# Stream 1's first four attention heads placed by products, in a transformer block on eight cores

**Profiler page.** How to read it: one execution, slowest core, us unless ns; L and a number is a source line. 1 busy time by engine, 2 the same in 40 slices (tenths; PEclk the granted TensorE clock), 3 DMA queues, 4 the chain that set the end, 5 groups by cost and what they waited for, 6 DMA issues and landing times.

```text
span 86.7 us, 1870 instructions; the slowest of 8 cores (84.9 to 86.7 us)
## 1 busy us (share of the span) xinstructions
PE 71.5 (82%) x636; PEld 47.7 (55%) x636; DVE 67.1 (77%) x218; ACT 46.7 (54%) x113; POOL 26.2 (30%) x70
## 2 busy tenths in 40 slices
PE   5948899979956793999999967999999999587550
PEld 3526798958735582845666524654474563255430
DVE  4954899999989896679999755979899444677840
ACT  5034986636231537770487964956687798003310
POOL 7237725730233356302543220020202530005000
PEclk9999999999999999999999999999999999999998
DMA  0953999910000000000004630000000000000011
GB/s 21 145 197 78 218 243 296 397 68 0 0 0 0 11 0 0 0 0 0 4 1 121 168 83 0 0 0 0 8 0 0 0 0 8 0 0 0 0 60 60
DMA packets 3321, 4.74 MB, mean 55 GB/s; under 512 B 240, under 2 KB 2800, under 8 KB 3056
## 3 DMA queue, kind: packets, MB, share of 16 engines
q1 hardware_dynamic: 3312, 4.63, 19.8%
HBM read 3.58 MB, written 0.26 MB: 44 GB/s over the span
## 4 chain that ended last, share of the span: by engine, by line
PE 46%; DVE 21%; issue 8%; ACT 7%; POOL 6%; DMA 4%; SPq 4%; DVEq 0%; POOLq 0%
PE p_o L969 7%; PE p_max L906 5%; DMA stack<-parts 4%; SPq L360 3%; POOL ln_rstd L411 3%; PE p_score L947 2%; PE p_score L941 2%; PE gen L880 2%; PE p_o L880 2%; PE p_score L683 2%; DVE neg_max L1234 2%; ACT parts L493 2%; DVE ln_stats L1015 2%; DVE f_gh L1194 2%; PE gen L770 2%
## 5 line engine op out<-in xcount | busy, mean ns | idle before, releaser
L1234 DVE TENSOR_REDUCE neg_max<-p_max 128x2 f32<-128x512 f32 x32 | 20.3, 684 | 3.9 <-PE p_max L906 3.8
L596 ACT ACTIVATE prob<-p_score 128x512 f32<-128x512 f32 x22 | 12.6, 602 | 5.4 <-PE p_score L947 2.9
L906 PE MATMUL p_max<-stack 64*128 64x256 bf16 x64 | 11.3, 273 | 1.5 <-DMA stack<-parts 1.4
L411 POOL TENSOR_TENSOR ln_rstd<-ln_v,minus_half 128x2 f32<-128x2 f32 x8 | 5.7, 712 | 16.8 <-DVE ln_v L1025 10.5
L969 PE MATMUL p_o<-prob,v_ones 128*32 128x256 f32 x128 | 8.6, 385 | 0.0
L906 PEld LDWEIGHTS p_max<-stack 64*128 64x128 bf16 x64 | 3.8, 94 | 7.1 <-DVE neg_max L1234 3.1
L458 POOL CAST neg_hi<-neg_max 128x8 bf16<-128x8 f32 (+2 forms) x8 | 1.6, 196 | 18.7 <-DVE neg_max L1234 18.7
L941 PE MATMUL p_score<-stack 64*128 64x256 bf16 x44 | 7.2, 272 | 0.0
L947 PE MATMUL p_score<-shift_rows,own 64*128 64x512 bf16 x22 | 7.1, 377 | 0.0
L527 ACT ACTIVATE gated<-gated 128x256 f32<-128x256 f32 x14 | 5.9, 421 | 1.5 <-DVE gated L1075 0.7
L596 ACT ACTIVATE prob<-gen 128x512 f32<-128x512 f32 x10 | 6.0, 600 | 0.1
(11 more groups left out here) (234 smaller groups left out, 180.8 us busy)
## 6 DMA issues: line engine op xcount, KB each, us to landing
select<-in_select SPq DMA_DIRECT2D x1, 1536.0 KB, 12.0
late<-in_late SPq DMA_DIRECT2D x1, 1062.5 KB, 7.6
stack<-parts SPq DMA_DIRECT2D x6, 128.0 KB, 3.0
early<-in_early SPq DMA_DIRECT2D x1, 257.5 KB, 4.0
x_in<-in_x SPq DMA_DIRECT2D x2, 128.0 KB, 3.4
values<-in_values SPq DMA_DIRECT2D x1, 256.0 KB, 4.5
out<-x SPq DMA_DIRECT2D x2, 128.0 KB, 1.9
masks<-in_masks SPq DMA_DIRECT2D x1, 128.0 KB, 3.0
```

Of the source, the lines that this page charges most:

```text
L411: pool.tensor_tensor(m["rstd"][:, :], m["v"][:, :], minus_half[:, :], ALU.pow).then_inc(s["rstd_done"].sem, 1)
L596: act.activation(prob[:, n % BATCH, :, :], p_score[head % 3][:, 0, :].rearrange("p (a t) -> p a t", a=2), ACT.Exp, scale=float(HD) ** -0.5 ...
L906: mm = pe.matmul(p_max[use % 2][:, 0, a * T:(a + 1) * T], q_stack[c][rows, p, a * P:(a + 1) * P], k_stack[c][rows, p, :], start=True, stop ...
L1234: dve.tensor_reduce(neg_max[:, at.c, :, half, n // 2], p_max[use % 2][:, 0, :].rearrange("p (a s) -> p a s", a=TILES), X, ALU.max, negate= ...
```

**Starting point.**

| | before |
|---|---|
| median of 3 runs | 89.73 us (89.12 to 89.92) |
| profiled execution, its own time | 88.49 us |
| its span, slowest core (1) | 86.7 us, cores 84.9 to 86.7 |
| granted TensorE clock by core | 0.989 to 1.000 |
| busy TensorE / VectorE / ScalarE / GpSimd | 71.5 / 67.1 / 46.7 / 26.2 us |
| TensorE, VectorE, ScalarE busy in 37 to 47 us | 9.85, 9.35, 5.32 of 10 us |
| the same in 47 to 57 us | 8.64, 7.33, 7.13 of 10 us |
| the same in 57 to 67 us | 9.85, 8.97, 7.43 of 10 us |
| chain that ended last, shares | TensorE 46%, VectorE 21%, transfer into the stack 4% |

**Reference program.**

```python
q = apply_rope((x @ Wq.T + bq).reshape(B, T, H, D))       # T = 256, H = 16, D = 8
k = apply_rope((x @ Wk.T + bk).reshape(B, T, H, D))
v = (x @ Wv.T + bv).reshape(B, T, H, D)
scores = jnp.einsum('bthd,bshd->bhts', q, k) / np.sqrt(D)
attn = jax.nn.softmax(scores, axis=-1)
out = jnp.einsum('bhts,bshd->bthd', attn, v).reshape(B, T, C) @ Wo.T + bo

x = x + L0_attn_a(layernorm(x)); x = x + L0_ffn(layernorm(x))
x = x + L0_attn_b(layernorm(x)); x = x + L0_ffn(layernorm(x))
```

**Modification.** Stream 1's first two stacks' worth of work is divided: its pairs 0 and 1 (heads 0 to 3) are read from a new buffer `lead`, which step stack0.1 fills by selection products; the pairs 2 to 7 are read from the stack that the six transfers fill as before (they still carry all pairs). The first max of stream 1 waits for the two copies into `lead`, and the fifth head's max (n == 2 * STACKED) for the transfers. The shift rows of both streams share one ring of four buffers instead of eight, with a wait of ScalarE for the scores of stream 0 that read the buffer. The steps' order and the count of warming products (products of zeros that keep TensorE active) change too.

```diff
--- before.py
+++ after.py
@@ -60,36 +60,37 @@
 LATE_SCALED = ("ln2", "ln4")
 ORDER = {
     "sync": """x_load.0 x_load.1 place0.1 place1.1 place3.1 place4.1 place2.1 place5.1 store.0 store.1""",
-    "gpsimd": """ln1_rstd.0 ln1_rstd.1 row_order.1 xo.0 tot1.0 tot2.0 tot4.0 tot8.0 tot16.0 tot32.0 tot1.1 tot2.1 tot4.1 tot8.1 tot16.1
-tot32.1 xo.1 ln2_rstd.0 x1b.0 ln2_rstd.1 ln3_rstd.0 x1b.1 x2o.0 rot_q.0 rest_q.0 lo_q.0 ln3_rstd.1 rot_q.1 shift0.0
-x2o.1 rest_q.1 lo_q.1 shift1.0 shift2.0 shift3.0 shift0.1 shift1.1 shift2.1 shift3.1 ln4_rstd.0 x3b.0 ln4_rstd.1 x3b.1""",
-    "scalar": """ln1_norm.0 ln1_xT.0 ln1_norm.1 tg.0 tk.0 q_out.0 ln1_xT.1 vo_out.0 scale1.0 scale2.0 tk.1 scale4.0 scale8.0 scale16.0
-tg.1 scale32.0 q_out.1 scale64.0 scale1.1 scale2.1 att.0 scale4.1 scale8.1 ln2_xT.0 scale16.1 scale32.1 scale64.1
-f1_exp.0 att.1 x1.0 f1_ghT_out.0 ln2_xT.1 ln3_norm.0 f1_exp.1 ln3_xT.0 x1.1 f1_ghT_out.1 hi_q.0 hi_k.0 mid_q.0 own.0
-mid_k.0 stack0.0 ln3_norm.1 wo_rows.1 ln3_xT.1 stack1.0 stack2.0 hi_q.1 hi_k.1 shift0.0 mid_q.1 mid_k.1 stack3.0
-score0.0 score1.0 shift1.0 score2.0 score3.0 score4.0 score5.0 shift2.0 score6.0 score7.0 score8.0 score9.0 shift3.0
-score10.0 score11.0 score12.0 score13.0 shift0.1 score14.0 score15.0 score0.1 score1.1 score2.1 score3.1 score4.1
-score5.1 shift1.1 score6.1 score7.1 x3.0 shift2.1 score8.1 score9.1 score10.1 ln4_xT.0 shift3.1 score11.1 score12.1
-score13.1 score14.1 score15.1 f2_exp.0 x3.1 ln4_xT.1 f2_exp.1 f2_ghT_out.0 f2_ghT_out.1""",
-    "tensor": """ln1_T.0 zg.0 zk.0 q.0 ln1_T.1 vo.0 lev0.0 zk.1 lev1.0 lev2.0 zg.1 q.1 v.0 lev4.0 lev8.0 lev16.0 lev32.0 lev64.0 lev0.1
-lev1.1 lev128.0 y.0 lev2.1 lev4.1 ln2_T.0 v.1 f1_routed.0 lev8.1 lev16.1 lev32.1 f1_base.0 lev64.1 lev128.1 y.1
-f1_ghT.0 f1_out.0 ln2_T.1 f1_routed.1 f1_base.1 ln3_T.0 bq.0 bqs.0 f1_ghT.1 bk.0 bks.0 bv.0 f1_out.1 stack0.0
-wo_rows.1 stack1.0 ln3_T.1 max0.0 max1.0 bqs.1 max2.0 bq.1 max3.0 bk.1 bks.1 max4.0 max5.0 stack2.0 max6.0 max7.0
-shift0.0 bv.1 max8.0 max9.0 stack3.0 max10.0 max11.0 score0.0 score1.0 shift1.0 score2.0 score3.0 max12.0 max13.0
-score4.0 shift2.0 max14.0 score5.0 score6.0 max15.0 av0.0 max0.1 score7.0 score8.0 max1.1 score9.0 max2.1 shift3.0
-max3.1 score10.0 score11.0 max4.1 score12.0 max5.1 av1.0 max6.1 score13.0 score14.0 max7.1 shift0.1 max8.1 score15.0
-score0.1 max9.1 av2.0 max10.1 score1.1 score2.1 max11.1 av3.0 score3.1 score4.1 score5.1 max12.1 max13.1 shift1.1 wo.0
-score6.1 score7.1 max14.1 av0.1 shift2.1 max15.1 score8.1 score9.1 score10.1 av1.1 shift3.1 ln4_T.0 score11.1
-score12.1 score13.1 f2_routed.0 score14.1 score15.1 av2.1 av3.1 wo.1 ln4_T.1 f2_routed.1 f2_base.1 f2_ghT.0 f2_base.0
-f2_out.0 f2_ghT.1 f2_out.1""",
-    "vector": """ln1_stats.0 ln1_norm.0 ln1_stats.1 ln1_norm.1 g.0 k.0 qm.0 scale1.0 diag.0 scale2.0 keep1.0 scale4.0 k.1 scale8.0
-keep2.0 scale16.0 v_out.0 scale32.0 g.1 scale64.0 keep4.0 qm.1 keep8.0 scale1.1 att.0 scale2.1 diag.1 scale4.1 keep1.1
-ln2_stats.0 scale8.1 keep2.1 scale16.1 v_out.1 scale32.1 f1_max.0 keep4.1 f1_rank.0 keep8.1 scale64.1 att.1 f1_weigh.0
-f1_gh.0 ln2_stats.1 own_rows.0 x2.0 ln3_stats.0 f1_max.1 ln3_norm.0 f1_rank.1 f1_weigh.1 f1_gh.1 rope_q.0 rope_k.0
-rot_k.0 x2.1 rest_k.0 lo_k.0 ln3_stats.1 ln3_norm.1 bv_out.0 max0.0 max1.0 max2.0 rope_q.1 max3.0 rope_k.1 max4.0
-max5.0 rot_k.1 max6.0 max7.0 rest_k.1 max8.0 max9.0 bv_out.1 lo_k.1 max10.0 max11.0 max12.0 max13.0 max14.0 max15.0
-max0.1 max1.1 max2.1 max3.1 max4.1 max5.1 max6.1 max7.1 norm0.0 max8.1 max9.1 max10.1 max11.1 norm1.0 oT.0 max12.1
-max13.1 ln4_stats.0 max14.1 max15.1 norm0.1 f2_max.0 f2_rank.0 norm1.1 oT.1 ln4_stats.1 f2_weigh.0 f2_gh.0 f2_max.1
+    "gpsimd": """ln1_rstd.0 ln1_rstd.1 tot1.0 xo.0 tot2.0 tot1.1 tot2.1 tot4.0 tot8.0 tot16.0 tot4.1 tot8.1 tot16.1 xo.1 tot32.0
+tot32.1 ln2_rstd.0 x1b.0 row_order.1 ln2_rstd.1 ln3_rstd.0 x1b.1 x2o.0 rot_q.0 rest_q.0 lo_q.0 ln3_rstd.1 shift0.0
+rot_q.1 rest_q.1 shift1.0 x2o.1 lo_q.1 shift2.0 shift3.0 shift0.1 shift1.1 shift2.1 shift3.1 ln4_rstd.0 x3b.0
+ln4_rstd.1 x3b.1""",
+    "scalar": """ln1_norm.0 ln1_xT.0 ln1_norm.1 tg.0 vo_out.0 ln1_xT.1 tk.0 q_out.0 tg.1 scale1.0 scale2.0 tk.1 q_out.1 scale4.0
+scale8.0 scale1.1 scale16.0 scale32.0 scale64.0 scale2.1 att.0 scale4.1 scale8.1 ln2_xT.0 scale16.1 scale32.1
+scale64.1 f1_exp.0 att.1 x1.0 f1_ghT_out.0 ln2_xT.1 ln3_norm.0 f1_exp.1 ln3_xT.0 x1.1 hi_q.0 f1_ghT_out.1 hi_k.0
+mid_q.0 mid_k.0 stack0.0 own.0 ln3_norm.1 stack1.0 ln3_xT.1 wo_rows.1 stack2.0 stack3.0 hi_q.1 shift0.0 hi_k.1 mid_q.1
+score0.0 score1.0 score2.0 shift1.0 score3.0 score4.0 mid_k.1 stack0.1 shift2.0 score5.0 score6.0 score7.0 score8.0
+shift3.0 score9.0 score10.0 score11.0 score12.0 score13.0 score14.0 score15.0 shift0.1 score0.1 score1.1 score2.1
+score3.1 shift1.1 score4.1 score5.1 score6.1 score7.1 shift2.1 score8.1 score9.1 x3.0 score10.1 shift3.1 score11.1
+score12.1 score13.1 score14.1 score15.1 ln4_xT.0 f2_exp.0 x3.1 ln4_xT.1 f2_exp.1 f2_ghT_out.0 f2_ghT_out.1""",
+    "tensor": """ln1_T.0 zg.0 vo.0 ln1_T.1 zk.0 q.0 zg.1 zk.1 lev0.0 lev1.0 q.1 lev2.0 v.0 v.1 lev1.1 lev0.1 lev4.0 lev8.0 lev16.0
+lev32.0 lev64.0 lev2.1 lev128.0 y.0 lev4.1 ln2_T.0 lev8.1 f1_routed.0 lev16.1 lev32.1 lev64.1 lev128.1 y.1 f1_ghT.0
+f1_base.0 f1_out.0 ln2_T.1 f1_routed.1 ln3_T.0 bq.0 bqs.0 bk.0 bks.0 f1_ghT.1 bv.0 f1_base.1 f1_out.1 wo_rows.1
+stack0.0 stack1.0 ln3_T.1 max0.0 max1.0 stack2.0 max2.0 max3.0 bqs.1 bk.1 bks.1 bq.1 max4.0 max5.0 stack3.0 bv.1
+shift0.0 max6.0 max7.0 score0.0 score1.0 max8.0 score2.0 max9.0 score3.0 max10.0 shift1.0 max11.0 score4.0 score5.0
+max12.0 score6.0 max13.0 stack0.1 shift2.0 max14.0 max15.0 av0.0 max0.1 score7.0 score8.0 max1.1 shift3.0 max2.1
+score9.0 score10.0 max3.1 score11.0 max4.1 score12.0 max5.1 av1.0 max6.1 score13.0 score14.0 max7.1 shift0.1 score15.0
+max8.1 av2.0 max9.1 score0.1 score1.1 max10.1 av3.0 score2.1 score3.1 score4.1 max11.1 max12.1 shift1.1 wo.0 max13.1
+score5.1 score6.1 score7.1 max14.1 av0.1 shift2.1 max15.1 score8.1 score9.1 score10.1 av1.1 shift3.1 score11.1
+score12.1 score13.1 ln4_T.0 score14.1 score15.1 av2.1 av3.1 f2_routed.0 wo.1 ln4_T.1 f2_routed.1 f2_base.1 f2_ghT.0
+f2_base.0 f2_out.0 f2_ghT.1 f2_out.1""",
+    "vector": """ln1_stats.0 ln1_norm.0 ln1_stats.1 ln1_norm.1 g.0 k.0 qm.0 g.1 scale1.0 diag.0 scale2.0 keep1.0 k.1 scale4.0 qm.1
+v_out.0 scale8.0 keep2.0 scale16.0 diag.1 keep4.0 scale32.0 scale1.1 keep8.0 scale64.0 att.0 scale2.1 keep1.1 scale4.1
+keep2.1 ln2_stats.0 scale8.1 keep4.1 scale16.1 v_out.1 keep8.1 scale32.1 f1_max.0 scale64.1 f1_rank.0 att.1 f1_weigh.0
+f1_gh.0 ln2_stats.1 x2.0 ln3_stats.0 f1_max.1 ln3_norm.0 f1_rank.1 f1_weigh.1 f1_gh.1 rope_q.0 rope_k.0 own_rows.0
+rot_k.0 rest_k.0 x2.1 bv_out.0 lo_k.0 ln3_stats.1 ln3_norm.1 max0.0 max1.0 max2.0 max3.0 rope_k.1 rot_k.1 rope_q.1
+max4.0 max5.0 bv_out.1 max6.0 max7.0 max8.0 max9.0 max10.0 max11.0 rest_k.1 max12.0 lo_k.1 max13.0 max14.0 max15.0
+max0.1 max1.1 max2.1 max3.1 max4.1 max5.1 max6.1 norm0.0 max7.1 max8.1 max9.1 max10.1 norm1.0 oT.0 max11.1 max12.1
+max13.1 ln4_stats.0 max14.1 max15.1 norm0.1 norm1.1 oT.1 f2_max.0 f2_rank.0 ln4_stats.1 f2_weigh.0 f2_gh.0 f2_max.1
 f2_rank.1 f2_weigh.1 f2_gh.1 x4.0 x4.1""",
 }
 SCHEDULE = {engine: [(word[:-2], int(word[-1])) for word in words.split()] for engine, words in ORDER.items()}
@@ -98,7 +99,8 @@
 
 WARM_COLUMNS = 256
 WARM = {
-    "start": (14, 0), "ln1_T": (4, 0), "ln3_T": (1, 0), "bq": (1, 0), "ln4_T": (0, 8), "f2_routed": (0, 1),
+    "start": (16, 0), "ln1_T": (3, 0), "f1_routed": (1, 0), "lev16": (0, 1), "ln3_T": (6, 0), "bq": (1, 0), "ln4_T":
+    (0, 7), "f2_routed": (0, 1),
 }
 
 
@@ -197,12 +199,19 @@
 
         stack = each("stack", [P, PAIRS, 2, T], BF16)
         q_stack, k_stack = ([stack[c][:, :, i, :] for c in range(STREAMS)] for i in range(2))
+
+        def rows_in(stacked, c, pair):
+
+            if c == BY_TRANSFER and pair < STACKED:
+                return lead[:, pair, 0 if stacked is q_stack else 1, :]
+            return stacked[c][:, pair, :]
+        lead = sb("lead", [P, STACKED, 2, T], BF16)
         v_ones = each("v_ones", [P, TILES * HEADS, V_STEP])
 
         neg_max = sb("neg_max", [P, STREAMS, TILES, 2, PAIRS])
         neg_hi = sb("neg_hi", [P, STREAMS, TILES, 2, PAIRS], BF16)
         shift_cols = [sb(f"shift_cols{n}", [P, TILES, P]) for n in range(2)]
-        shift_rows = [[sb(f"shift_rows{c}_{b}", [P, T], BF16) for b in range(SHIFTS)] for c in range(STREAMS)]
+        shift_rows = [[sb(f"shift_rows{b}", [P, T], BF16) for b in range(SHIFTS)]] * STREAMS
         own_rows, own = sb("own_rows", [P, GROUP_PAIRS]), sb("own", [P, GROUP_PAIRS, P], BF16)
         prob = sb("prob", [P, BATCH, TILES, T])
         o_turned = [each(f"o_turned{b}_", [P, T // V_STEP, V_STEP]) for b in range(BATCHES)]
@@ -221,6 +230,14 @@
 
 
         stack_bank = [gen[0], p_o]
+
+        def bank_of(c, u, n):
+
+            return stack_bank[n]
+
+        def before(c, u, n):
+
+            return 2 * (STACKS * c + u) + n - 1
 
```

(26 more changed lines are left out.)

**Effect.** Slower: a run takes 2.2% more time than it did.

| | before | changed |
|---|---|---|
| median, runs of one chip, alternating | 89.83 us (89.12 to 90.45, 4 runs) | 91.12 us (90.94 to 91.65, 4 runs) |
| ratio | | 1.0215, 95% interval 1.0149 to 1.0281 |
| spans of the profiled execution by core | 84.9 to 86.7 us | 87.2 to 89.9 us |
| mean over the cores of the span | 85.9 us | 88.3 us |

What follows compares the result with a forecast made beforehand. TensorE and VectorE were taken as nearly full in a pipeline of heads that stops once, between the streams. TensorE hardly gains, so half of VectorE's 1.3 us was counted: 0.6 us faster, 89.1 us likeliest, range 87.8 to 90.6 us.

Steps and rivals of the forecast that it cites:

- The wait of 2.04 us on VectorE and 1.36 us on TensorE: Between the streams, stream 1's first maxima wait for the six transfers; TensorE idles 1.36 us and VectorE 2.04 us.
- The price of the products: Twelve products for stream 1's first four heads add 0.66 and 0.66 us to TensorE, nearly using up its 1.36 us idle.
- which was to gain 1.3 us: Stream 1's first reduction on VectorE begins at about 51.7 instead of 53.1 us; half of the 1.3 us was counted.
- the time at which the keys are ready: The remainder of stream 1's keys moves behind three more reductions of about 0.62 us, from about 46.8 to about 49.1 us.
- The transfers were forecast to go out later: Transfers leave up to 2.4 us later, land at about 55 us; fifth head wanted near 54.3, giving back up to 0.7 us.
- The reordering ahead of attention: The changed order of steps ahead of attention was counted as nothing.
- The strongest way to slower: Late transfers hold up the fifth head by over 1 us after TensorE paid 1.32 us for products; about 91.0 us.
- The ring of shift rows: Sharing the ring costs nothing, as stream 0's scores of a group are long done.

**Why the prediction was wrong.**

The change was forecast at 89.1 us, 0.6 us faster, with a range of 87.8 to 90.6 us. It measured 91.12 us beside 89.83, ratio 1.0215 (1.0149 to 1.0281).

The main cause: the change puts twelve selection products, 1.3 us, on a TensorE that has hardly any time left between the two streams, to end a wait for the transfers that only one core of the profiled execution had, and it puts them behind a new order of the layers ahead of attention that starts attention more than 1 us later. Each of the two is enough for a loss. With the products alone, in the old order, the kernel took 90.87 us in the mean beside 89.09 (ratio 1.020, 1.0118 to 1.0282), and the stretch from stream 0's first maximum to stream 1's grew from 13.88 to 15.36 us. With the order ahead of attention alone it took 90.89 and 91.96 us beside 89.09 (ratio 1.0262, 1.0091 to 1.0433), and the first maximum came 1.75 us later in the mean of the cores. They do not add up. With attention in its new order the products cost less, 14.47 us instead of 15.36, and cores with a quick start reach stream 0's first maximum at 38.62 us in the changed kernel, at 39.11 with the new order ahead of attention alone.

Point by point:

- The wait of 2.04 us on VectorE and 1.36 us on TensorE, read from the slowest core, was taken as the kernel's. This is the first step that failed. Core 1 alone waited for the transfers, whose longest took 3.8 us there and at most 3.2 us elsewhere. On the other seven cores TensorE went from stream 0's values straight to stream 1's first maximum, and VectorE stood idle 0.61 us for that. Core 1 had become the slowest by this wait, and four others ended within 0.5 us of it without one (86.2 to 86.6 us against 86.7), so removing it wholly could give the time little. How often a core has such a wait is known from few profiles: none did in one other kernel with the six transfers, two of eight with the new order ahead of attention alone.
- The price of the products, 1.32 us on TensorE, was right: 0.83 and 0.82 us long, 0.67 us from start to start. The sum set it against 1.36 us of idle time. On seven cores nothing stood against it, and VectorE, which was to gain 1.3 us, lost 0.59 us in the changed kernel (14.47 against 13.88) and 1.48 us with the products in the old order. Even on core 1, which had the wait, VectorE gained 0.84 us (15.31 to 14.47). A part of that miss is the time at which the keys are ready: the forecast moved their last part by 2.3 us, though the three reductions of 0.62 us that it names make 1.9, and it moved by 2.65 us, counted from stream 0's first maximum.
- The transfers were forecast to go out later and to hold up the fifth head by up to 0.7 us. That held in kind, on all cores: TensorE waited 0.59 to 0.90 us for them and VectorE 0.60 to 0.92 us. Their lateness has its reason in the order: on core 1 the middle part of the keys is rounded by ScalarE behind five exponentials, at 51.91 us, and four further transfers follow it at intervals of 0.65 us, the last landing 3.60 us after 54.95. With the new order and no products every core waited 2.5 to 4.3 us there and the kernel took 94.39 and 94.85 us beside 89.52. So the products repair what the new order does to the transfers, and that is no gain against the old order, in which the transfers were in time on seven cores.
- The reordering ahead of attention was counted as nothing. This is the second step that failed: 38.22 to 39.55 us in the mean of the cores up to stream 0's first maximum, and 1.1 to 1.2 us between cores whose first products ran at like speed. Part of it is one move. With nothing changed but the products of the value and output weights and stream 1's first transpose put ahead of the keys' and queries' products, the kernel took 91.22 us in the mean beside 89.52 (ratio 1.019, 1.0125 to 1.0254): the keys' gate of stream 0, from which the whole chain of the first layer hangs, started at 9.83 instead of 8.60 us on cores with a quick start. In the changed kernel, which has this move among others, it is at 9.42 to 9.61 us on such cores.
- The strongest way to slower was given as late transfers that hold up the fifth head by over 1 us, on top of products already paid, at about 91.0 us. That the time came out there is luck: the wait stayed under 1 us on every core, and the stretch in which it lies, from stream 1's first maximum to the end, grew by 0.67 us in the mean, of 2.4 us between the two profiles.
- The ring of shift rows was forecast to cost nothing. With the products alone, which has the ring as well, the stretch behind stream 1's first maximum took 33.57 to 34.06 us (mean 33.79, before 33.64), so the ring cost at most 0.15 us in the mean; it was not tried by itself.

What stays open is how the loss divides. With the old order put back ahead of attention, and attention as changed, the executions that are compared took 91.22 and 91.61 us, no less than the changed kernel. In the mean of the cores this kernel stands 1.24 us above before and 0.55 below the changed one, while the order ahead of attention alone costs 1.93. The time is that of the slowest of eight cores, and a slow start, which comes by chance, costs a core as much as the effect, as the last section shows.

**What to carry to other kernels.**

Before a wait is priced, look at it on every core: the page shows the slowest, and it may be slow by that very wait. Work added to close a gap costs up to its full length on each core that has no gap. A move in the first few microseconds, ahead of the operation from which the longest chain hangs, was paid in full here (1.23 us at the gate, 1.29 us at the first maximum), so an order that is changed throughout is read from its beginning and not only where the named change acts. And where chance gives some cores a slow start, compare cores of like start, or the mean of all cores over several executions, before a difference is put down to the change.

**What the runs showed of the hardware.**

TensorE runs its first products at two speeds, and which cores get the slower one differs from run to run. In the changed kernel the same products took, on core 1 and on core 5:

```profile
7.42 1.22 PE L703 MATMUL p_o<-ln_xT,early 128*128 128x256 f32 x2 [0.47 <-ACT ln_xT L510]
...
9.71 1.91 PE L703 MATMUL p_max<-ln_xT,early 128*128 128x256 f32 x4
```

```profile
6.98 0.70 PE L703 MATMUL p_o<-ln_xT,early 128*128 128x256 f32 x2 [0.47 <-ACT ln_xT L510]
...
8.38 1.03 PE L703 MATMUL p_max<-ln_xT,early 128*128 128x256 f32 x4
```

From the start of the four products to that of the next one it is 1.71 us on core 1 and 0.87 on core 5, close to a factor of two, though the windows of these microseconds give the granted clock as 1.00, so the level is read here from the durations, and is no more than inferred. The Trainium skill, in "TensorE: Matmul & The Clock Gate", Part 1, says that the array's clock has two levels, 1.2 and 2.4 GHz, and that the number of products at the lower one at a kernel's start varies from run to run. The trace agrees: four of eight cores had 1.22 us instead of 0.70 in the profiled execution of before, four in that of the changed kernel, where a fifth had 0.70 but 1.91 us for the four products behind, and six in that of the kernel with the old order put back, whose order and zero products up to there are those of before. It moves a core by about 1.3 us: in the kernel before, the slow starters reach attention at 38.72 to 39.08 us and the quick ones at 37.36 to 37.79.

A long idle stretch costs a second time. With the transfers late and no products, TensorE of core 5 was busy 0.58 of the 4 us from 52 to 56 us, and in the 4 us behind it the granted clock was 0.57, so between the two levels of 1.2 and 2.4 GHz in the mean of the stretch; from 57 to 59 us it was 0.50, the lower level, and from 60 us on 1.00 again. The stretch from stream 1's first maximum to the end took 34.59 us in the mean, where four cores with the same order of attention, and no wait for transfers, took 33.42 to 33.79. So about 1 us was lost behind the wait; this is an estimate, as the two kernels differ in the products too.
